# A field-attention tower on one core: the order of two exponentials on ScalarE, and of the octets' preparation on VectorE

### What is the reference?

```python
for wq, wk, wv, cw in params:                 # two layers
    x0_wk = inputs * wk                       # inputs: 512 x 40 x 32
    x0_wv = inputs * wv
    xi_wq = res * wq                          # res: the inputs, then the first layer's out
    phi = jnp.einsum('bfk,bgk->bkfg', x0_wk, xi_wq)
    alpha = jax.nn.softmax(phi, axis=2)       # over the 40 fields f
    x = alpha * jnp.transpose(x0_wv, (0, 2, 1))[:, :, :, None]
    out = jnp.einsum('bkc,cj->bjk', x.reshape(Bb, Kk, -1), cw[0])
    res = out
z = jnp.concatenate(outs, axis=1).sum(axis=-1)
h = relu([z, dense_ctx] @ W_top1 + b_top1); h = relu(h @ W_top2 + b_top2); y = h @ W_top3
```

### What does the change do?

Two things are written in another order; no instruction is added or taken away, and the semaphores and their counts stay as they are.

```diff
--- before.py
+++ after.py
@@ -453,12 +453,9 @@
                     for h in range(2):
                         dve.stream_shuffle(r1_dup[:, h, :], r1[:, :], [KH * h + k % KH for k in range(K)]).then_inc(r1_spread, 1)
                 if prev:
-                    normalise(n - 1, 0)
+                    for b in range(GROUPS):
+                        normalise(n - 1, b)
                 prepare(n)
-                if prev:
-                    normalise(n - 1, 1)
-                    normalise(n - 1, 2)
-                    normalise(n - 1, 3)
 
             for n in range(FIRST, LAST):
                 step(n)
@@ -555,12 +552,12 @@
                     exp1(n, 3)
                 if prev:
                     spread(n - 1, 3)
+                if here:
+                    exp1(n, 4)
                 if tile(n + 4):
                     m = n + 4
                     act.wait_ge(args0_ready, m + 1)
                     act.activation(x0[m % 2], x0[m % 2], ACT.Exp).then_inc(exp0_ready, 1)
-                if here:
-                    exp1(n, 4)
 
             def copy_z(k):
                 if z0_tiles(k):
```

### What did one profiled run look like?

One profiled execution on the slowest core, in us unless ns is written; L12 is line 12 of the kernel. 1 busy time (PEld: TensorE's weight loads), 2 busy tenths in 40 slices (PEclk: granted clock), 3 DMA queues, 4 the chain that ended last, 5 costly groups with the idle time before them and its releaser, 6 DMA issues.

```text
span 2994.5 us, 89650 instructions
## 1 busy us (share of the span) xinstructions
PE 2669.3 (89%) x40592; PEld 1968.7 (66%) x40592; DVE 2028.0 (68%) x1698; ACT 1833.9 (61%) x2138; POOL 1916.2 (64%) x984
## 2 busy tenths in 40 slices
PE   1689999899999999899999999999999999999976
PEld 1566676676766766666676767667676676767742
DVE  0477777677777777677777777767777777776650
ACT  0456666666666666666666666666666666666640
POOL 6868677566667777566567777757565666666410
PEclk9899999999999999999999999999999999999977
DMA  1011222222222222222222223222222222222232
GB/s 32 27 40 53 62 87 75 78 85 78 90 74 80 83 84 89 70 79 84 78 85 84 87 79 91 79 69 85 82 85 73 80 87 76 83 85 88 85 94 90
DMA packets 136297, 231.94 MB, mean 77 GB/s; under 512 B 16635, under 2 KB 103483, under 8 KB 135916
## 3 DMA queue, kind: packets, MB, share of 16 engines
q1 hardware_dynamic: 130796, 223.56, 24.7%
q0 software_dynamic: 5120, 2.63, 0.5%
HBM read 213.02 MB, written 13.11 MB: 76 GB/s over the span
## 4 chain that ended last, share of the span: by engine, by line
PE 45%; DVE 24%; ACT 15%; issue 8%; DMA 6%; POOL 3%; ACTq 0%; POOLq 0%
DVE e L393 20%; PE bank_r L634 17%; PE wide L650 7%; ACT e L492 6%; ACT bank_i L499 6%; PE wide L625 6%; PE bank_r L661 5%; PE bank_q L674 3%; DMA inv_bc<-inverse 3%; DMA inverse<-inv 2%; PE bank_q L682 2%; DVE best L420 2%; PE bank_q L691 2%; PE bank_z L703 1%; POOL rows L291 1%
## 5 line engine op out<-in xcount | busy, mean ns | idle before, releaser
L393 DVE TENSOR_TENSOR e<-e,bank_i 128x2000 f32<-128x2000 f32 x512 | 1145.1, 2237 | 559.3 <-ACT bank_i L499 559.3
L492 ACT ACTIVATE e<-wide 128x1600 f32<-128x1600 f32 x640 | 958.4, 1497 | 128.8 <-PE wide L650 127.2
L650 PE MATMUL wide<-xr,diag 32*128 32x200 f32 x10240 | 620.3, 356 | 99.5 <-ACT e L492 85.7
L634 PE MATMUL bank_r<-cw,x0t 128*128 128x200 f32 x3328 | 634.2, 342 | 3.3 <-ACT x0t L513 3.3
L650 PEld LDWEIGHTS wide<-xr,diag 32*128 32x128 f32 x10240 | 423.9, 185 | 294.2 <-ACT e L492 183.5
L661 PE MATMUL bank_r<-e,consts 128*32 128x200 f32 x10240 | 541.4, 340 | 70.6 <-ACT e L492 70.6
L634 PEld LDWEIGHTS bank_r<-cw,x0t 128*128 128x128 f32 x3328 | 555.8, 191 | 64.2 <-issue 60.3
L305 POOL TENSOR_TENSOR diag<-wd,consts 128x1280 f32<-128x1280 f32 x128 | 306.9, 2397 | 310.0 <-PE wide L650 309.7
L499 ACT COPY bank_i<-inv_bc 128x400 f32<-128x400 f32 x512 | 263.0, 514 | 366.0 <-DVE e L393 212.8
L674 PE MATMUL bank_q<-e,vsel 128*32 128x200 f32 x8192 | 458.3, 342 | 30.9 <-DVE e L393 30.8
L317 POOL TENSOR_TENSOR vsel<-vt,mask_w 128x320 f32<-128x320 f32 x128 | 103.4, 808 | 594.5 <-PE bank_q L682 594.5
(11 more groups left out here) (64 smaller groups left out, 1828.7 us busy)
## 6 DMA issues: line engine op xcount, KB each, us to landing
inv_bc<-inverse SPq DMA_DIRECT2D x512, 200.0 KB, 3.2
cw<-in_cw SPq DMA_DIRECT2D x320, 312.5 KB
inverse<-inv SPq DMA_DIRECT2D x128, 100.0 KB
rows<-in_tbl,ids_sb POOLq DMA_INDIRECT x160, 2.4
cw<-in_cw SPq DMA_DIRECT2D x1, 1200.0 KB, 6.2
e<-in_w SPq DMA_DIRECT2D x1, 800.0 KB
e<-in_w SPq DMA_DIRECT2D x1, 512.0 KB
consts<-in_consts SPq DMA_DIRECT2D x1, 156.0 KB, 2.3
```

The source lines that it names most:

```text
L393: dve.tensor_tensor(part, part, inv_ps.unsqueeze(1).to_broadcast([P, NI, 2 * G1]), ALU.mult).then_inc(norm1_ready, 1)
L492: act.activation(e1[n % 2][:, :, i, :], wide[:, :, 0:2 * G1], ACT.Exp).then_inc(exp1_ready, 1)
L634: last = pe.matmul(res_ps, x0t[:, c, :], cw0[:, c, :], start=c == 0, stop=c == TCHUNKS - 1)
L650: last = pe.matmul(wide[:, b, h * G1:(h + 1) * G1], diag[at_b, h, i, :, :].rearrange("p k f -> p (k f)"), xr[n % 2][at_b, h, :], start=Tru ...
```

### How long did it take before?

| | us |
|---|---|
| median of three runs | 3010.71 |
| lowest and highest | 3005.1, 3028.73 |
| profiled execution, its own time | 2996.33 |
| profiled execution, span of its instructions | 2994.5 |
| TensorE busy (matmul) | 2669.3, 89% of the span |
| VectorE busy | 2028.0, 68% |
| GpSimd busy | 1916.2, 64% |
| ScalarE busy | 1833.9, 61% |
| TensorE's granted clock, mean | 0.974 of full speed |

### What happened to the run time?

The edit saved 5.6% of the run time.

The changed kernel takes **2845.16 us** (median of four runs, 2844.65 to 2846.26) against 3010.28 before (3005.1 to 3028.73). The ratio is 0.9442, with a 95% interval of 0.9402 to 0.9482. Its profiled execution took 2844.70 us, with a span of 2842.9. TensorE's mean granted clock was 0.977 of full speed in it and 0.974 before; the clock is not where the gain comes from, since stretch 124, which has no first layer's exponential and no preparation, lasts 20.12 us in both profiles.

The account below looks back on a forecast made before the run. TensorE, 89% busy, was held to wait for ScalarE's exponential before its column sums. Gains of 99.7 (exponential) and 54.9 (preparation) less 4.0 gave 150.6 us, from 3003.5 to 2853 us; range 2832 to 2908.

Parts of the forecast that it names:

- The bound: TensorE, busy 89% of the span; its column sums wait for ScalarE's exponential L492 116 times, 70.6 us in all.
- part one: ScalarE: first layer's exponential L561 goes behind the fifth L492; 0.84 us per ordinary step, 0.61 at n mod 8 = 2, 99.7 us.
- Part two: VectorE: the octets' preparation goes behind the four normalisations, away from GpSimd's L342; 54.9 us gained, less 4.0.
- the lock: VectorE instructions with two SBUF inputs and GpSimd instructions reading SBUF exclude each other; L420 averages 3106 ns, 0.48 us alone.
- the sum: Whole kernel: 99.7 + 54.9 - 4.0 = 150.6 us gained.
- The base: Starting time for the subtraction: 3003.5 us, the middle of the profiled execution's 2996.33 and the median 3010.71.
- The price at the new place: Preparation ahead of reciprocal L439 makes it 0.7 to 1.0 us late; charged 0.2 us in 20 stretches, 4 us.
- The 14 us that it could have cost: If L305 only began when L420 comes, the reciprocal would be 1.9 us late: 15 x 0.9 = 14 us less gain.
- The late inverse: Stretch 59: the inverse's write through DRAM follows a cw1 piece, reads issued 6.5 us in, not 4.0; 1.4 to 1.5 lost.
- the room: Normalisation 0, behind reciprocal and inverse's DMAs, may be 1.0 us later without changing anything.
- the slower case of 172 us: Rival: the inverse's write falls behind a cw1 piece in each of 123 steps, 172 us lost, 3025 us; chance 0.02.

Follow-up runs that it names:

- only-VectorE kernel: The changed kernel with the first layer's exponential back ahead of the fifth second-layer one, so only the octets' preparation is moved: 2943.31 us, ratio 0.9753.
- the first experiment: The changed kernel with the octets' preparation back between normalisation 0 and 1, so only ScalarE's exponential is moved: 2917.56 us, ratio 0.9675.

### Why was the prediction right, and where it was off?

- **The bound and part one.** 0.84 us for an ordinary stretch was read from stretch 124; 20.97 became 20.12 or 20.13. The only-VectorE kernel stands 98 us above the changed one (99.4 by the spans), 99.7 were predicted for this part. For n mod 8 = 2 I had 0.61 (21.23 to 20.62), and stretch 122, which has no preparation, lasts 20.61.
- **Part two, the lock.** The step held: L420 was dear for meeting L342, and lasts 987 ns on average behind the normalisations. Its size I had from one execution, 54.9 us less 4 to give back, and there it fits: 52.2 us by the spans, and the whole span fell by 151.6 us where the sum was 150.6. (The four stretches for which I wrote 15.4 us make 15.1; a fifth, of 21.51 us, makes the rest.) In the timed runs the part is worth more: the whole change brings 165 us and the first experiment is 72 above the changed kernel. As I read it, an execution loses more or fewer of the meetings with L342, and the profiled one had lost few (three of 16 with n mod 8 = 1; six in the first experiment's). The two traces show that the number differs; that it explains the medians is not shown.
- **The base is the term that was off.** I took the middle of 2996.33 and 3010.71 and got 2853, 8 us too high. The 14 us between the profiled execution and the median belong to the kernel before alone, as the scatter of the two kernels says (18 us against 2), and may go with its race, which is not shown. From the profiled execution's own time the sum gives 2845.7, and it took 2844.70. That this fits to 1 us is partly luck: it holds for an execution that lost few meetings, while the profiled execution of the first experiment, with the preparation at the same old place, has a span 67.9 us above the changed kernel's and not 52.2.
- **The price at the new place.** I had charged 4 us and a reciprocal about 1.0 us late in the stretches in which GpSimd gathers. Apart from stretches 27 and 59, it is at most 0.4 us late there, as stretch 67 shows: it ends at 1518.57 and lasts 20.07 us, where those without a gather last 19.70. (Stretch 123 lasts 20.48, but doesn't begin late.)

```profile
1515.88 2.41 POOL L305 TENSOR_TENSOR diag<-wd,consts 128x1280 f32<-128x1280 f32 x1
...
1517.36 1.29 DVE L420 TENSOR_TENSOR best<-best,best_neg 128x320 f32<-128x320 f32 x1
...
1518.57 1.40 DVE L439 RECIPROCAL inv<-bank_r 128x200 f32<-128x200 f32 x1
```

  L305 starts 17.4 us into this stretch and not 18.8, because this step has two gathers where the earlier trace rows has three, and because the stretch itself begins 0.77 late. At n mod 8 = 2 the reciprocal is late by 0.77 (21.38 against 20.61), where I said 0.7, and the next stretch is shorter by as much: 19.70 against 20.48. Nothing spills over. Over all 127 stretches the price is near nothing: the kernel with the preparation ahead of the normalisations, where it is never late, is 1.7 us shorter. Normalisation 1 starts at 11.0 us in the stretches with n mod 8 = 3, and I had said 11.4; it would be 11.78, as in stretch 123, had the stretch not begun 0.77 late.
- **The Trainium skill**, SBUF — State Buffer, "Who interferes with whom": the rule that the second to start waits for the whole instruction of the first agrees with every meeting here: in the twelve traces, the instructions L407, L413 and L420 (one line later in two of the kernels) came 454 times while a GpSimd product was running with more than 0.13 us to go, and ended 0.33 to 0.37 us behind it each time. The 14 us that it could have cost did not arise, as L305 had started 1.9 us before L420 or L407 came, or 1.5 to 1.8 where GpSimd gathers.
- **The rivals.** The late inverse stays in the two stretches that had it: stretch 59 lasts 21.10 and stretch 27 20.67, where the others with n mod 8 = 3 and a preparation last 19.69 to 20.09. It did not spread. But the reading that it comes from the write's place behind a piece of cw1 does not hold. In the profile before, a piece is issued 1.1 us ahead of the write in all 15 stretches from 11 to 123 with n mod 8 = 3. In 13 of them the reads follow 2.98 to 3.35 us behind the write, against 2.50 to 2.66 where no piece is near, and only in 27 and 59 4.88 and 5.09. So the order costs about 0.6 us, which the room takes, and the slower case of 172 us was priced from an exception. What is special about stretches 27 and 59 stays open.

### What carries over to other kernels?

Where one engine is busy for 90%, look at what the other engines have queued ahead of the instruction that it waits for, and put whatever is wanted only in the next step behind it; the ends of a loop, where such work is absent, measure the gain in advance. A small VectorE instruction with two SBUF operands costs what the GpSimd instruction that started ahead of it has left to run, and here 0.35 us more, so place it by GpSimd's timeline, not by VectorE's idle time. If the kernel's executions scatter and one of its parts is a race between two engines, take the base of a forecast from the execution whose rows were summed.

### What did the runs show of the hardware?

A VectorE instruction that waits for GpSimd's reads gets its turn between two GpSimd instructions that follow each other without a gap: L420 ended 0.35 us behind L332 while L336 had already started and then took 3.01 us instead of 2.88. L356 took 1.83 instead of 1.55 behind L420. The order of the two starts decides to the hundredth of a microsecond: in the profiles of the kernel before and of the first experiment, L407, L413 and L420 took 3.86 to 3.94 us in the 13 cases in which L342 had started 0.01 to 0.07 ahead of them, and 0.48 to 0.50 in the 23 in which it started 0.01 to 0.11 behind. Reductions on VectorE didn't take part in it: all 16 of L433 last 810 to 821 ns, before the change, where L342 runs beside it, and after, where L305 does.
